# Weighted rows of every second quad computed on GpSimd between its gathers, in a fused graph-network kernel

## What was changed

The product of every odd quad moves from DVE to POOL, with the same operands. POOL issues the gathers of quads 0 to 7 first, and then for each quad q computes the product if q is odd and issues the gathers of quad q + 8. The semaphore of the product becomes one for each buffer.

```diff
-        bx_ready, bx_T, scan_done, r_T, u_ready = (...)
+        bx_ready = sem2("bx_ready")
+        bx_T, scan_done, r_T, u_ready = (...)
...
             pool.wait_ge(idx_ready, 1)
+            def weigh_rows(q):
+                pool.wait_ge(sums_ready, 1)
+                wait_past(pool, bx_T, q - 1)
+                nc.gpsimd.tensor_tensor(bx[q % 2], G[:, QUAD * q:QUAD * q + QUAD, :],
+                                        bw[:, QUAD * q:QUAD * q + QUAD].unsqueeze(2).to_broadcast([P, QUAD, F]),
+                                        ALU.mult).then_inc(bx_ready[q % 2], 1)
+
+            AHEAD = XD - 1
+            for q in range(AHEAD):
+                gather_nodes(q)
             for q in range(NQ):
-                gather_nodes(q)
+                if q % 2:
+                    weigh_rows(q)
+                if q + AHEAD < NQ:
+                    gather_nodes(q + AHEAD)
...
                 wait_past(dve, bx_T, q - 1)
                 v.tensor_tensor(bx[s], G[:, QUAD * q:QUAD * q + QUAD, :],
                                 bw[:, QUAD * q:QUAD * q + QUAD].unsqueeze(2).to_broadcast([P, QUAD, F]),
-                                ALU.mult).then_inc(bx_ready, 1)
+                                ALU.mult).then_inc(bx_ready[s], 1)
...
                 def weighted(n):
-                    if live(qw, NQ):
+                    if live(qw, NQ) and qw % 2 == 0:
                         weigh(qw, sw)
...
                 if live(q, NQ):
-                    pe.wait_ge(bx_ready, q + 1)
+                    pe.wait_ge(bx_ready[qs], qh + 1)
                     wait_past(pe, scan_done, q - 1)
```

More of the change, by code:

```diff
@@ L279, in gnn_kernel @@
         arow_in, xd_in, u_stored = sem2("arow_in"), [sem(f"xd_in_{k}") for k in range(XD)], sem2("u_stored")
-        bx_ready, bx_T, scan_done, r_T, u_ready = (sem(n) for n in ("bx_ready", "bx_T", "scan_done", "r_T", "u_ready"))
+        bx_ready = sem2("bx_ready")
+        bx_T, scan_done, r_T, u_ready = (sem(n) for n in ("bx_T", "scan_done", "r_T", "u_ready"))
         a_done, a_stored = sem("a_done"), sem("a_stored")
```

## What the kernel has to compute

```python
# x: (100000, 128) f32; src, dst: 25000 edges, sorted by dst
gathered = x[src]                                   # one row per edge
scores = gathered @ W[0]
w = exp(scores - segment_max(scores, dst)[dst])
w_norm = w / maximum(segment_sum(w, dst), 1e-20)[dst]
x = layernorm(x + segment_sum(w_norm[:, None] * gathered, dst))
# second layer: edge messages multiplied per node, then
x = layernorm(x + L1(x, edge_attr, edge_weight, src, dst))
```

## Baseline

| | before |
|---|---|
| median of 3 runs | 1148.18 us (1147.61 to 1148.95) |
| the profiled execution's own time | 1149.28 us |
| its span | 1147.5 us |
| DVE busy | 1072.6 us (93%) |
| ACT busy | 974.2 us (85%) |
| POOL busy | 805.9 us (70%) |
| PE busy | 688.6 us (60%) |
| DVE, ACT, POOL busy in 450 to 500 us (second stage) | 47.17, 47.49, 37.64 us |
| DMA share and rate in 450 to 500 us | 0.99, 341 GB/s |
| first and last start of the product on DVE | 321.6 and 574.3 us |

### Profiler output for the unedited kernel

How to read it: one execution, slowest core, us unless ns; L and a number is a source line. 1 busy time by engine, 2 the same in 40 slices (tenths; PEclk the granted TensorE clock), 3 DMA queues, 4 the chain that set the end, 5 groups by cost and what they waited for, 6 DMA issues and landing times.

```text
span 1147.5 us, 21377 instructions
## 1 busy us (share of the span) xinstructions
PE 688.6 (60%) x2844; PEld 364.3 (32%) x2913; DVE 1072.6 (93%) x4731; ACT 974.2 (85%) x3781; POOL 805.9 (70%) x788
## 2 busy tenths in 40 slices
PE   0577777777467777777826555555555555555550
PEld 0333333333233333333313332332332332233230
DVE  8999999999889999999938999999999999999993
ACT  1599999999579999999947998998998899899882
POOL 6777767777747777777037677777777777777644
PEclk9999999999789999999966668668767767866875
DMA  6588888888479999999853443443544444354320
GB/s 175 161 272 285 285 270 271 291 279 256 146 240 345 335 342 342 337 344 342 284 163 101 118 116 104 131 127 114 126 138 117 122 138 127 113 136 133 118 78 29
DMA packets 160924, 228.08 MB, mean 199 GB/s; under 512 B 22496, under 2 KB 103104, under 8 KB 160854
## 3 DMA queue, kind: packets, MB, share of 16 engines
q1 hardware_dynamic: 135766, 191.14, 50.8%
q0 software_dynamic: 25088, 36.32, 12.5%
HBM read 165.39 MB, written 77.09 MB: 211 GB/s over the span
## 4 chain that ended last, share of the span: by engine, by line
POOL 30%; DVE 23%; ACT 21%; issue 20%; PE 3%; DMA 1%; SPq 1%; ACTq 1%; DVEq 0%; POOLq 0%; another core or an unknown queue 0%
POOL out_dram L506 17%; POOL gathered L463 13%; ACT work L1119 9%; ACT ajunk L1095 8%; DVE work L541 6%; DVE junk L733 4%; DVE junk L745 2%; DVE work L723 2%; PE bank L1250 1%; ACT work L1086 1%; ACT work L1085 1%; ACT work L1102 1%; DVE work L844 0%; DVE tile L737 0%; DVE work L681 0%
## 5 line engine op out<-in xcount | busy, mean ns | idle before, releaser
L1250 PE MATMUL bank<-work,ident 128*128 128x512 f32 x392 | 219.3, 642 | 105.2 <-ACT work L1119 90.6
L463 POOL DMA_INDIRECT gathered<-node_rows,row_idx x196 | 206.0, 1051 | 104.2 <-issue 60.7
L506 POOL DMA_INDIRECT out_dram<-work,out_idx x196 | 197.8, 1009 | 85.9 <-issue 57.3
L463 POOL DMA_INDIRECT gathered<-in_x,src_i x196 | 204.4, 1043 | 68.0 <-issue 60.9
L463 POOL DMA_INDIRECT work<-in_x,out_idx x196 | 197.4, 1007 | 75.1 <-issue 53.7
L1352 PE MATMUL bank<-work,w2s 128*128 128x512 f32 x98 | 100.7, 1131 | 212.0 <-DVE work L1013 212.0
L1119 ACT ACTIVATE work<-bank,work 128x128 f32<-128x128 f32 x784 | 221.1, 417 | 2.3 <-DVE work L688 0.4
L1095 ACT ACTIVATE ajunk<-bank 128x128 f32<-128x128 f32 x784 | 204.0, 290 | 21.4 <-ACT work L1086 12.0
L1095 ACT ACTIVATION_READ_ACCUMULATOR ajunk<-bank 128x1 f32 x784 | 173.6, 221 | 0.0
L541 DVE BATCH_NORM_STATS2 work<-work 128x6 f32<-128x128 f32 x784 | 172.1, 279 | 0.1
L1250 PEld LDWEIGHTS bank<-work,ident 128*128 128x128 f32 x392 | 63.5, 192 | 168.4 <-ACT work L1119 95.1
(11 more groups left out here) (206 smaller groups left out, 1802.2 us busy)
## 6 DMA issues: line engine op xcount, KB each, us to landing
work<-in_x SPq DMA_DIRECT2D x98, 512.0 KB
out_dram<-work SPq DMA_DIRECT2D x97, 512.0 KB
work<-decay_flat SPq DMA_DIRECT2D x49, 256.0 KB
node_rows<-work SPq DMA_DIRECT2D x49, 256.0 KB, 4.7
work<-in_weight_flat SPq DMA_DIRECT2D x49, 256.0 KB, 4.3
work<-cont_flat SPq DMA_DIRECT2D x49, 256.0 KB, 3.8
work<-in_attr SPq DMA_DIRECT2D x48, 256.0 KB, 2.9
gathered<-node_rows SPq DMA_DIRECT2D x47, 256.0 KB, 3.0
```

The lines of the kernel that those rows point to most:

```text
L463: nc.gpsimd.indirect_dma_start(dst, None, table, bass.IndirectOffsetOnAxis(ap=idx[:, t:t + 1], axis=0), bounds_check=bound, oob_is_err=Fal ...
L506: nc.gpsimd.indirect_dma_start(out, bass.IndirectOffsetOnAxis(ap=out_idx[:, t:t + 1], axis=0), o[s][:, j, :], None, bounds_check=last_node ...
L1250: mm(D[s][b][:, :], ident[:, :], xo[k][:, QUAD * b:QUAD * (b + 1), :], start=True, stop=False)
```

## Timing with the edit

New time over old: 1.1124, so slower.

The changed kernel takes 1277.62 us (median of 4 runs, 1277.19 to 1279.58) against 1148.43 us before (4 runs). The ratio is 1.1124, with a 95% interval of 1.111 to 1.1138. The profiled execution has a span of 1277.8 us.

What follows compares the result with a forecast made beforehand. The prediction took the second stage to be paced by a ring of ScalarE, VectorE and TensorE. A pair of steps would go from 10.5 to about 14 us, 20 x 3.5 = +70 us, giving 1218 us, range 1192 to 1240.

Steps and rivals of the forecast that it cites:

- the sign and the place: Whole kernel: slower, chance 0.95, by 70 us, all in the second stage.
- the gathers ahead of product Q wait for the sums of quad Q-2: Second stage, POOL: gathers of quad Q+7 wait for those sums, delaying each of 20 pairs by 3.5 us.
- four gathers take 5.2 us and the product 1.4: Second stage, POOL: gathers run from 466.08 to 471.3 us, then the product takes an estimated 1.4 us.
- TensorE fills the next octet 0.2 us after the transposes: Second stage, TensorE: transposes end at 473.5 us, the fill starts at 473.7 instead of 470.16.
- the squares and the next node sums are merely moved by 3.5 us: Second stage, ScalarE and VectorE: squares move 3.5 us with the fill, node sums follow; a pair becomes about 14 us.
- the third stage is untouched: Third stage: the change does not affect it.
- The way to the other side: Second stage: gathers run ahead, products are ready, VectorE's freed 16 us show partly, about 1143 us; chance of faster 0.03.

## Afterwards

### Why the prediction missed its size and had the sign and the place right

The prediction was 1218 us, within 1192 to 1240; measured were 1277.62. It forecast a loss of 70 us, and the loss was 129.

**The main cause.** The product of an odd quad Q stands on POOL behind the four gathers of quad Q+7. These wait for a buffer that VectorE's node sums of quad Q-2 free, and those sums belong to the very step in which TensorE must transpose product Q. TensorE, ScalarE and VectorE then wait for POOL, and the next node sums come later for it. The pair of steps went from 10.5 to 17.1 us on average, 20 times, with no engine full. Two runs show it. With the gathers issued seven quads ahead instead of eight, and all 24 products still on POOL, the kernel took 1172.05 us. With the products back on VectorE and a dummy of 0.2 us in their place behind the gathers, it took 1269.61. So the place in the order, with what it brings about, makes over nine tenths of the loss; taking 0.84 us out of each product gave back 8 us. A part of the 17.1 us is TensorE's clock, which fell to 0.50 behind each long wait, about 2 us a pair.

**That the gathers ahead of product Q wait for the sums of quad Q-2, so that the delay comes again in every pair, 20 times:** right. In the trace of the changed kernel TensorE waits 20 times for POOL's product, 87.7 us in all, up to 4.4 us each.

**That four gathers take 5.2 us and the product 1.4:** near. From the first gather to the product were 4.93 us, and the product took 1.05 (its signal to TensorE's start included 1.10). These terms were 0.3 and 0.4 us too large. The Trainium skill, GPSIMD Engine Reference, section 4.1 (Engine selection), puts two-input elementwise work on GpSimd at about twice VectorE's time. Here it is 1.047 us against 0.677, a factor of 1.55, so the measured factor is the smaller one.

**That TensorE fills the next octet 0.2 us after the transposes, and that the squares and the next node sums are merely moved by 3.5 us:** this is the step that failed. The prediction counted 6.4 us from the start of the transposes (472.8) to the next node sums (475.7 + 3.5 = 479.2). The trace shows 10.19 in the turn read, and 9.91 to 10.34 in the 20. In the kernel before the same way took 8.1 us, from the transposes at 467.59 to the node sums of the same quad:

```profile
475.67 0.69 DVE L858 TENSOR_TENSOR work<-bank,work 128x512 f32<-128x512 f32 x1
```

Two things are in the 3.8 us that were missed:

- The fill needs more than a free TensorE. In ScalarE's order the copy of the statistics, which TensorE transposes only after the product, stands ahead of the outputs that free the bank (a wait of 4.84 us, then 0.38 and 2.17 us of ScalarE's work). So the fill started 2.92 us after the transposes began, not 0.9. What the kernel before had on this way, 8.1 against 6.4 us, is 1.7 us that could be read from the trace of before.
- The granted clock of TensorE fell to 0.50, its 1.2 GHz level, behind the idle wait (4.3 to 4.4 us each time). Transposes took 1.12 instead of 0.60 us, a fill 2.07 instead of 1.10. This makes the other 2.1 us of a pair (10.19 against 8.1). With 16 extra matmuls that filled most of TensorE's wait, the way was 7.77 to 8.16 us in 14 of 20 pairs, with a clock of 1.00 where it was read, and the kernel took 1249.18, 28.4 us less; in the other six the way was 9.46 to 9.76, one of them at a clock of 0.82. The Trainium skill, TensorE: Matmul & The Clock Gate, section "What's actually happening", has the clock halved at rest and released by activity; the traces agree, with 0.50 behind the idle wait, and 1.00 in 450 to 500 us with the wait filled.

The account closes: 14.0 us were forecast for a pair, less 0.3 and 0.4, plus 1.7 and 2.1, is 17.1, and 19 pairs of 17.1 against 10.5 make 125 of the 129 us.

**That the third stage is untouched:** right. Its first loads came 130.4 us later and its length stayed.

**The way to the other side, in which gathers run ahead of the need and the freed time of VectorE (24 x 0.683 = 16.4 us) shows:** it did not come, and not even with the loop open. With the gathers issued six quads ahead the kernel took 1166.24 us, 1.4% over the one before. POOL's four gathers of 1.30 us fill 5.2 of the 5.27 us of a step, so the product has no room, and the pair took 11.53 us where eight gathers and a product make 11.45. VectorE's time was not freed either: its instruction of 128x8 that met POOL's product was held until the product ended, 1.2 us a pair against the 0.68 taken away.

### What to carry to other kernels

Before work is moved to an engine that runs ahead, follow what its queue stands behind: here each product came behind gathers that waited for a buffer freed two quads back, and one buffer less of lead was worth 106 us. An in-order engine whose wait is lengthened holds back everything queued behind that wait, also for other engines, so the time from that point to the next release has to be read along every engine's own order, not taken from the nearest row. And where TensorE gets a new idle wait, price what follows it at the lower clock as well: here transposes went from 0.60 to 1.12 us.

### What was not expected of the hardware

- A semaphore raised by POOL as an instruction of its own was not held up by the gathers ahead of it: with it as POOL's only signal the kernel took 1150.14 us and TensorE's transposes started 2.4 us before the last of those gathers, while a product of 128x4 elements (0.206 us) in the same place gave 1269.61 us.
- The clock's share was about a third of the pair's growth: 2.1 of 6.6 us. Matmuls without any use, 3.7 us a pair, made the kernel 28.4 us faster; 26 of them, behind the last quads too, made it 6.8 us slower than none.
- POOL's product can hold up VectorE, and whether it does depends on what VectorE is at. In the changed kernel VectorE was idle beside all 20 products that cost time. With the gathers six quads ahead, a VectorE instruction of 128x8 took 0.750 us on average in 340 to 560 us where it took 0.155 before the change, and one that started just ahead of POOL's product took 1.34 us and ended with it. POOL's product did not get longer (1.032 to 1.058 us, against 1.038 to 1.057).
